# Attention in half layers, with the causal zeros put in by GpSimd after the exponential

## The chip, the cores and the metric

The kernel runs on one core of a Trainium2 chip. Its time is the device time of one launch in microseconds (us); lower is better. The engines are TensorE (PE, with its weight loads shown apart as PEld), VectorE (DVE), ScalarE (ACT), GpSimd (POOL), and SyncE (SP), which here only issues DMAs. Each engine works through its own instructions in order and waits on semaphores for the others.

## The reference

The input is a batch of 16 sequences, 256 positions of 256 features. Three parts follow one another:

```python
# part x: 16 heads of 64, with a given bias per head, added twice
scores = einsum('bhqd,bhkd->bhqk', qh / sqrt(64), kh) + bias + graph_attn_bias
x = layernorm(softmax(scores) @ vh @ wo + bo + x)
# part a (causal, keys from x) and part b (not causal, keys from ctx): 16 heads of 16
energy = einsum('bhsk,bhtk->bhst', Q, K)
lengths = sum(energy[:, :, 0, :] != 0, axis=-1)
energy = where(cols >= lengths, -inf, energy)
if causal: energy = where(cols[None, :] > cols[:, None], -inf, energy)
z = softmax(energy / sqrt(16)) @ V
x = layernorm(x + z)
# part f: two 256x256 layers with a relu, residual, layernorm
```

## The kernel before

All four parts of different sequences are interleaved: a text table, SCHEDULE, gives the order of some 190 steps of one round, each with a lag in sequences (`a.Bt3:1` works on the sequence before that of `x.sc0`). Every engine walks the same table and executes its share of each step. So a step's place in the table is its place in the queue of every engine that takes part, SP and POOL included.

Part x, for each of 8 pairs of heads p: `x.qk` projects queries and keys, `x.sc` (PE line 1132) makes scores, DVE adds the bias (line 857), `x.ex` is the exponential on ACT (714), `x.rc` the reciprocal of the sums on DVE (865) and the scaling of the ring tile by POOL (642), `x.tn` turns the weights on PE (1145) and ACT copies them to PT (722), `x.wg` multiplies by V. `x.pr` projects (line 1074, as all plain products are), `x.in` turns the next sequence's inputs, for which POOL adds a bias row (633).

Parts a and b, called layers, have 8 pairs of heads each, head p of group 0 with head p of group 1. `q`, `k`: projections; their parts go to DRAM and come back stacked into the tiles QS and KS (SP steps `qs`, `ks`). `first` makes the first row's scores, from which DVE finds the lengths and writes a row "drop" that goes to DRAM and back into KS with `ks`. `A0` to `A7`: scores with queries as rows (lines 1255 and 1258), only to find each row's maximum on DVE (979). `mT` transposes all maxima in one go (1282), DVE copies them (991), SP stores them (step `mT`) and loads them as a row of QS (step `mx`). `Bt0` to `Bt7`: the same scores turned, keys as rows, with drop and maximum in the product (1294); ACT takes the exponential into PT (735). `Bw0` to `Bw3`: each multiplies two pairs by V (1317), `z` turns the result back, DVE divides and normalises; `n` finishes the norm.

In the causal layer, minus 1e30 is added above the diagonal by small bf16 products of `pick` with `mask_q` in `A` (1266) and with `mask_k` in `Bt` (1300): eight of them to a pair in each.

PSUM has four slots of two banks. A score step takes a whole slot, other steps one bank; they go round the four slots in the order of the table, and a step waits until the previous holder of its slot was read, by DVE for `x.sc` and `A`, by ACT for `x.tn` and `Bt`. PT has four buffers, used in turn by all `x.tn` and `Bt` ("common ring").

Of the kernel before, what the change touches and what calls it, by code (L numbers as in the profile page):

```python
# [44 lines left out]
x.sc0 x.ex0 x.n:1 x.v1 b.v:3 a.T:1 b.mx:3 b.Bt0:3 b.Bt1:3 x.rc0 x.sc1 b.Bt2:3 a.q:1 b.Bt3:3 b.Bw0:3 b.Bt4:3  # L45
b.Bt5:3 a.k:1 b.Bw1:3 b.Bt6:3 a.n:2 b.Bt7:3 x.qk2 a.qs:1 a.first:1 b.Bw2:3 x.ex1 b.Bw3:3 x.qk3 x.tn0 x.rc1
x.v2 a.len:1 b.z:3 x.tn1 x.v3 x.sc2 x.ex2 x.sc3 x.wg0 x.rc2 x.wg1 a.ks:1 b.n:3 x.ex3 a.v:1 x.qk4 x.rc3 f.T:3
x.qk5 a.A0:1 a.A1:1 x.tn2 a.A2:1 a.A3:1 x.tn3 a.A4:1 a.A5:1 a.A6:1 x.sc4 x.wg2 x.wg3 a.A7:1 x.sc5 x.ex4 x.rc4
b.ld:2 f.h:3 x.qk6 x.ex5 a.mT:1 x.rc5 x.pr0 b.T:2 a.mx:1 x.tn4 f.o:3 x.qk7 x.tn5 b.cT:2 b.q:2 x.sc6 a.Bt0:1
x.ex6 x.sc7 x.rc6 x.wg4 x.ld:-1 x.wg5 f.n:3 a.Bt1:1 f.st:3 a.Bt2:1 b.k:2 a.Bt3:1 a.Bw0:1 a.Bt4:1 a.Bt5:1  # L50
# [1359 lines left out]
```

## Time and profile before

| | us |
|---|---|
| median of 3 runs (lowest, highest) | 1638.04 (1632.12, 1638.35) |
| the profiled execution | 1636.0 |
| its span, first to last instruction | 1634.2 |
| PE busy | 1472.3 (90%) |
| DVE busy | 1133.0 (69%) |
| ACT busy | 941.3 (58%) |
| POOL busy | 390.2 (24%) |

Busy time of PE is modelled: products overlap, so the distance between starts tells more than the durations. A round of the table takes 92.1 us in the middle of the run: the two-product group of line 1282 stands at 809.70 us in one round and at 901.78 in the next. Filling and draining of the pipeline stand at the two ends of the span.

### The profile page before, as it was taken

The page shows a single profiled execution, that of the slowest core. Times are in us where ns is not written, and L with a number is a line of the kernel's source. Part 1 is how long each engine was busy: PE and PEld are TensorE (multiplying, and loading weights), DVE is VectorE, ACT ScalarE, POOL GpSimd, SP SyncE. Part 2 cuts the span into 40 slices and gives each one's busy share as a digit, 9 for nine tenths or more (in the row PEclk, how much of TensorE's full clock was granted, in tenths as well). Part 3 has the DMA queues.
Part 4 walks back from the last instruction along what each step waited for, and adds up shares of the span by engine and source line. Part 5 has one row for each costly group of instructions (what it writes and reads, how often), then busy time and mean ns, then how long its engine had stood idle before and what let it go on. Part 6 is the DMA issues. An engine that isn't in the chain of part 4 may idle for free.

```text
span 1634.2 us, 38316 instructions
## 1 busy us (share of the span) xinstructions
PE 1472.3 (90%) x14360; PEld 1190.1 (73%) x14360; DVE 1133.0 (69%) x3474; ACT 941.3 (58%) x2221; POOL 390.2 (24%) x761
## 2 busy tenths in 40 slices
PE   3979999999999999999999999999999999978545
PEld 2767777878787787878787787878778787866333
DVE  2345567778867677878867676877867777867563
ACT  3757565655565765656566665666566665643202
POOL 2322221323222221322223221322223222310000
PEclk9989999999999999999999999999999999988765
DMA  5252453443445353443444353434444343323120
GB/s 174 92 161 87 131 174 103 124 124 107 125 138 151 106 159 109 132 118 109 138 137 151 106 159 97 126 113 121 149 138 151 106 141 109 119 82 117 48 85 8
DMA packets 156533, 197.02 MB, mean 121 GB/s; under 512 B 12336, under 2 KB 149312, under 8 KB 150080
## 3 DMA queue, kind: packets, MB, share of 16 engines
q1 hardware_dynamic: 156352, 194.57, 39.6%
q8 instruction: 118, 1.93, 0.5%
q14 instruction: 63, 0.52, 0.1%
HBM read 138.69 MB, written 55.57 MB: 119 GB/s over the span
## 4 chain that ended last, share of the span: by engine, by line
PE 62%; DVE 18%; DMA 7%; ACT 6%; issue 4%; POOL 1%; SPq 1%; DVEq 0%; POOLq 0%; ACTq 0%
PE SC L1074 26%; PE SC L1317 5%; PE SC L1294 5%; PE SC L1132 5%; DVE neg_max L979 5%; PE SC L1145 5%; PE SC L1160 4%; ACT ring L714 3%; PE SC L1255 3%; DMA KS<-scratch 3%; PE SC L1266 2%; PE SC L1258 2%; ACT PT L735 1%; PE SC L1300 1%; DVE tmp L1005 1%
## 5 line engine op out<-in xcount | busy, mean ns | idle before, releaser
L642 POOL TENSOR_SCALAR ring<-ring,rec 128x256 f32<-128x256 f32 x512 | 251.9, 510 | 683.2 <-DVE rec L865 683.2
L979 DVE TENSOR_REDUCE neg_max<-SC 128x3 f32<-128x384 f32 (+1 forms) x512 | 283.3, 618 | 32.9 <-PE SC L1266 18.5
L714 ACT ACTIVATE ring<-ring,low 128x256 f32<-128x256 f32 x512 | 253.3, 498 | 59.5 <-DVE low L857 59.5
L735 ACT ACTIVATE PT<-SC 128x768 f32<-128x768 f32 (+1 forms) x256 | 223.5, 917 | 71.0 <-PE SC L1294 53.9
L857 DVE CUSTOM_DVE_ANT_0 ring<-SC,ring 128x256 f32<-128x256 f32 x512 | 183.8, 419 | 44.6 <-DMA ring<-in_fside 27.7
L722 ACT ACTIVATE PT<-SC 128x1024 f32<-128x1024 f32 x128 | 129.6, 1025 | 97.4 <-PE SC L1145 96.9
L650 POOL TENSOR_SCALAR veps<-mv 128x2 f32<-128x2 f32 x64 | 30.7, 480 | 480.8 <-DVE mv L829 480.8
L1294 PE MATMUL SC<-QS,KS 50*128 50x256 f32 (+3 forms) x1024 | 128.4, 332 | 16.9 <-DMA QS<-max_scratch 12.8
L1132 PE MATMUL SC<-KT,QT 64*128 64x256 f32 x1024 | 139.3, 395 | 0.0
L1145 PE MATMUL SC<-ident,ring 128*128 128x128 f32 x1024 | 133.2, 275 | 2.4 <-POOL ring L642 2.0
L1160 PE MATMUL SC<-PT,V 128*64 128x256 f32 x1024 | 129.2, 390 | 3.8 <-ACT PT L722 3.6
L1294 PEld LDWEIGHTS SC<-QS,KS 64*128 64x128 f32 (+1 forms) x1024 | 88.6, 192 | 58.5 <-issue 51.5
L1317 PE MATMUL SC<-PT,V 128*32 128x256 f32 (+1 forms) x2048 | 123.5, 365 | 5.3 <-ACT PT L735 5.3
L698 ACT ACTIVATE QT<-SC,bq_col 128x256 f32<-128x256 f32 x128 | 60.2, 471 | 117.4 <-PE SC L1074 117.4
L1145 PEld LDWEIGHTS SC<-ident,ring 128*128 128x128 f32 x1024 | 113.2, 141 | 6.9 <-issue 2.6
L1132 PEld LDWEIGHTS SC<-KT,QT 64*128 64x128 f32 x1024 | 91.9, 188 | 18.2 <-issue 10.3
L1160 PEld LDWEIGHTS SC<-PT,V 128*64 128x64 f32 x1024 | 66.8, 137 | 51.8 <-issue 11.8
L714 ACT ACTIVATION_READ_ACCUMULATOR ring<-ring,low 128x1 f32 x512 | 97.1, 190 | 0.0
L727 ACT ACTIVATE ctx_T_hi<-SC 128x256 fp32r<-128x256 f32 x128 | 44.6, 373 | 86.2 <-PE SC L1160 86.2
L1317 PEld LDWEIGHTS SC<-PT,V 128*32 128x32 f32 x2048 | 55.9, 111 | 51.6 <-issue 14.3
L705 ACT ACTIVATE V<-SC 128x512 f32<-128x512 f32 x64 | 37.9, 591 | 94.9 <-PE SC L1074 94.9
L1258 PE MATMUL SC<-KS,QS 64*128 64x256 f32 (+1 forms) x512 | 59.7, 336 | 31.1 <-DMA KS<-scratch 21.8
(195 smaller groups left out, 3849.6 us busy)
## 6 DMA issues: line engine op xcount, KB each, us to landing
ring<-in_fside SPq DMA_DIRECT2D x128, 512.0 KB, 4.1
scratch<-qk_parts SPq DMA_DIRECT2D x192, 256.0 KB, 2.6
QS<-scratch SPq DMA_DIRECT2D x32, 768.0 KB, 5.1
KS<-scratch SPq DMA_DIRECT2D x32, 768.0 KB, 6.6
c_nat<-in_ctx SPq DMA_DIRECT2D x32, 256.0 KB, 4.6
x_nat<-in_x SPq DMA_DIRECT2D x16, 256.0 KB, 3.4
out<-xb SPq DMA_DIRECT2D x16, 256.0 KB, 2.1
ring<-in_w0q SPq DMA_DIRECT2D x1, 1024.0 KB, 5.2
```

The costliest lines, as they stand in the source:

```text
L642: ins = g.tensor_scalar(s, s, rec0[:, p % NR, a, qh:qh + 1], 1.0, ALU.mult, ALU.mult)
L714: ins = s.activation(s_, s_, ACT.Exp, bias=low[:, p % NR, a, qh:qh + 1], scale=-1.0, accum_out=sums[:, p % NR, a, qh:qh + 1])
L722: s.activation(PTa[:, n % NPT], slot_of((f"x.tn{p}", j)), ACT.Copy).then_inc(exp_done, 1)
L735: s.activation(PTa[:, n % NPT, :, cols], slot_of(pair)[:, :, cols], ACT.Exp, scale=scale)\
L857: ins = v.tensor_tensor_reduce(out=s, in0=w[:, a, qh * S:(qh + 1) * S], in1=s, scale=-2.0, scalar=3.0e38, op0=ALU.add, op1=ALU.min, accum_ ...
L979: v.tensor_reduce(out=neg_max[:, 0:blocks, NP * gr + p], in_=w[:, gr, 0:blocks * width] .rearrange("p (h t) -> p h t", h=blocks), axis=AX. ...
L1074: ins = t.matmul(dst, a, b, start=start and k == 0, stop=stop and k == len(terms) - 1)
L1132: ins = t.matmul(w[:, a, qh * S:(qh + 1) * S], QT0[r, p % 2, qh * P:(qh + 1) * P], KT0[r, p % 2, :], start=True, stop=True)
L1145: ins = t.transpose(w[:, a, kh * S + qh * P:kh * S + (qh + 1) * P], ring[:, p % NR, a, qh, kh * P:(kh + 1) * P], ident[:, :])
L1160: ins = t.matmul(w[r, 0:S], V0[:, kh, 2 * p + a, :], PTa[:, n % NPT, a, kh * S:(kh + 1) * S], start=kh == 0, stop=kh == 1, tile_position=( ...
L1294: ins = t.matmul(scores_t[:, gr, kh * S:(kh + 1) * S - lo], KS1[r, p, kh * P:(kh + 1) * P], QS1[r, p, lo:S], start=True, stop=m == "b")
L1317: ins = t.matmul(w[r:r + 32, lo:S], V1[:, kh, NP * gr + 2 * u + c // 2, :], PTa[:, n[c // 2] % NPT, gr, kh * S:(kh + 1) * S - lo], start=k ...
```

## The change

Layers are cut in halves of four pairs. `mT`, `mx`, `qs` and `ks` exist once per half (`mT0`, `mT1` and so on), with semaphores of their own; `A4` now waits only for the second half of QS and KS, and `Bt0` only for the maxima of the first four pairs. The mask products of `Bt` are gone. In their place POOL has the step `sm`: after the exponential of a causal pair it puts zeros above the diagonal of PT, and `Bw` of the causal layer waits for POOL (causal_done) and not for ACT. `mask_q` in `A` stays. The table is written anew.

```diff
-a.Bw1:1 a.Bt6:1 a.Bt7:1 b.qs:2 x.ex7 b.first:2 a.Bw2:1 x.rc7 b.ks:2 x.in:-1 a.Bw3:1 b.len:2 a.z:1 x.tn6 x.tn7
-x.wg6 b.A0:2 b.A1:2 x.wg7 b.A2:2 x.qk0:-1 b.A3:2 b.A4:2 x.pr1 b.A5:2 b.A6:2 x.v0:-1 b.A7:2 x.qk1:-1 x.ln
-b.mT:2
+x.rc7 b.ks0:2 x.wg4 a.Bw1:1 a.Bt4:1 a.sm4:1 f.n:3 x.wg5 a.Bt5:1 a.sm5:1 a.Bt6:1 a.sm6:1 f.st:3 a.Bt7:1 a.sm7:1
+b.A0:2 b.qs1:2 b.A1:2 b.ks1:2 a.Bw2:1 b.A2:2 x.qk0:-1 x.tn6 b.A3:2 x.tn7 b.A4:2 x.qk1:-1 b.mT0:2 b.A5:2 b.A6:2
+b.mx0:2 x.sc0:-1 x.ex0:-1 x.sc1:-1 a.Bw3:1 b.A7:2 x.wg6 x.wg7 b.v:2 x.rc0:-1 x.ex1:-1 b.Bt0:2 b.mT1:2 a.z:1
...
-                sp.dma_start(KS1[loaded].bitcast(F32), stacked[n % 2, 1]).then_inc(stacks_in, 16)
+                sp.dma_start(KS1[loaded, half].bitcast(F32), stacked[n % 2, 1, :, half]).then_inc(stacks_in[g], 16)
...
+            def causal(m, j, p):
+
+                n = pairs[f"a.Bt{p}", j]
+                pool.wait_ge(exp_done, n + 1)
+                w = PTa[:, n % NPT].rearrange("p g (h q) -> p g h q", h=2)[:, :, :, 0:P]
+                g.affine_select(out=w, in_=w, compare_op=ALU.is_ge, fill=0.0, base=0, pattern=[[0, 2], [0, 2], [1, P]],
+                                channel_multiplier=-1).then_inc(causal_done, 1)
...
-                if p == 0:
+                if p % 4 == 0:
                     n = layer("first", m, j) + 1
-                    pe.wait_ge(stacks_in, 16 * STACK_LOADS * n)
-                    pe.wait_ge(drop_in, 32 * n)
+                    pe.wait_ge(stacks_in[p // 4], 16 * STACK_LOADS * n)
+                    pe.wait_ge(drop_in[p // 4], 32 * n)
...
                     for gr in range(2):
                         r = rows_of(gr, 1)
                         ins = t.matmul(scores_t[:, gr, kh * S:(kh + 1) * S - lo], KS1[r, p, kh * P:(kh + 1) * P],
-                                       QS1[r, p, lo:S], start=True, stop=m == "b")
-                    if m == "a":
-                        for e in range(2):
-                            for gr in range(2):
-                                r = slice(HP * gr, HP * gr + HP)
-                                ins = t.matmul(scores_t[:, gr, kh * S:kh * S + HP * (e + 1)],
-                                               pick[r, HP * (1 - e):HP * (1 - e) + P],
-                                               mask_k[r, HP * (1 - e):P], start=False, stop=e == 1)
+                                       QS1[r, p, lo:S], start=True, stop=True)
...
-                pe.wait_ge(exp_done, n[1] + 1)
+                if m == "a":
+                    pe.wait_ge(causal_done, NP * j + 2 * u + 2)
+                else:
+                    pe.wait_ge(exp_done, n[1] + 1)
```

PE before, from the last causal turn (`a.Bt7`: 1294 with its masks 1300) to `a.Bw2` (1317); line 1217 between them is `b.first`:

```order
L1294 MATMUL SC<-QS,KS 128x256 [waits work_free3,work_free2]
L1294 MATMUL SC<-QS,KS 128x256
L1300 MATMUL SC<-mask_k,pick 128x64 x2
L1300 MATMUL SC<-mask_k,pick 128x128 x2
L1294 MATMUL SC<-QS,KS 128x128 x2
L1300 MATMUL SC<-mask_k,pick 128x64 x2
L1300 MATMUL SC<-mask_k,pick 128x128 x2
L1217 MATMUL SC<-K,Q0blk 128x256 [waits exp_done,k1_ready,q0blk_ready]
L1217 MATMUL SC<-K,Q0blk 128x256
L1317 MATMUL SC<-PT,V 32x256 [waits exp_done]
```

PE now, at the same place (line 1313 is the turn, 1277 `b.A`, 1332 `Bw`):

```order
L1313 MATMUL SC<-QS,KS 128x256 [waits work_free5,work_free4]
L1313 MATMUL SC<-QS,KS 128x256
L1313 MATMUL SC<-QS,KS 128x128 x2
L1277 MATMUL SC<-KS,QS 128x256 [waits exp_done,drop_in0,stacks_in0]
L1277 MATMUL SC<-KS,QS 128x256 x3
L1277 MATMUL SC<-KS,QS 128x256 [waits exp_done]
L1277 MATMUL SC<-KS,QS 128x256 x3
L1332 MATMUL SC<-PT,V 32x256 [waits exp_done,causal_done]
L1332 MATMUL SC<-PT,V 32x256 x3
```

A causal turn is four products where it was twelve, `b.A0` and `b.A1` stand between `a.Bt7` and `a.Bw2`, and `a.Bw2` waits for POOL.

POOL before, the stretch of `x.rc6`, `x.rc7`, `x.in` and the causal layer's norm:

```order
L642 TENSOR_SCALAR ring<-ring,rec 128x256 [waits rec0_ready]
L642 TENSOR_SCALAR ring<-ring,rec 128x256 x3
L642 TENSOR_SCALAR ring<-ring,rec 128x256 [waits rec0_ready]
L642 TENSOR_SCALAR ring<-ring,rec 128x256 x3
L633 TENSOR_TENSOR x_nat<-x_nat,rows 128x256 [waits work_full6]
L633 TENSOR_TENSOR x_nat<-x_nat,rows 128x256
L650 TENSOR_SCALAR veps<-mv 128x2 [waits stats_ready]
```

POOL now (651 is the scaling, 642 the bias row, 659 the new step `sm`; the last row is `sm4` to `sm7`):

```order
L659 AFFINE_SELECT PT<-PT 128x4x128 [waits exp_done] x2
L651 TENSOR_SCALAR ring<-ring,rec 128x256 [waits rec0_ready]
L651 TENSOR_SCALAR ring<-ring,rec 128x256 x3
L642 TENSOR_TENSOR x_nat<-x_nat,rows 128x256 [waits work_full4]
L642 TENSOR_TENSOR x_nat<-x_nat,rows 128x256
L651 TENSOR_SCALAR ring<-ring,rec 128x256 [waits rec0_ready]
L651 TENSOR_SCALAR ring<-ring,rec 128x256 x3
L659 AFFINE_SELECT PT<-PT 128x4x128 [waits exp_done] x4
```

The four new operations of the second half stand behind both scalings and the bias row.

## Rows read from the trace of the kernel before

**Rows 1.** One stretch: us; busy of PE, PEld, DVE, ACT, POOL; clock, DMA

```profile
765.00:856.00 91.00, 88.42 (x890) 71.51 (x889) 68.88 (x213) 57.21 (x136) 23.99 (x46) 1.00 0.44 130
```

**Rows 2.** PE's waits, 401 to 1311 us: us in total, times, longest

```profile
PE SC L1258 <- DMA KS<-scratch: 7.2, 10, 1.7
PE SC L1294 <- DMA QS<-max_scratch: 6.8, 10, 0.8
PE SC L1329 <- ACT z_raw L756: 4.7, 10, 0.5
PE SC L1258 <- DVE x_nat L879: 4.6, 10, 0.5
```

**Rows 3.** PE's timeline, two causal turns: start, us, operation

```profile
872.85 0.38 PE L1294 MATMUL SC<-QS,KS 64*128 64x256 f32 x2
873.07 0.26 PE L1300 MATMUL SC<-mask_k,pick 64*128 64x64 bf16 x4
873.14 0.31 PE L1294 MATMUL SC<-QS,KS 64*128 64x128 f32 x2
873.28 0.26 PE L1300 MATMUL SC<-mask_k,pick 64*128 64x64 bf16 x4
873.35 0.37 PE L1294 MATMUL SC<-QS,KS 64*128 64x256 f32 x2
```

**Rows 4.** PE's timeline, turns of the other layer and what follows

```profile
817.04 0.51 PE L1294 MATMUL SC<-QS,KS 64*128 64x256 f32 x4
817.48 0.38 PE L1074 MATMUL SC<-T_hi,w1q_hi 128*128 128x256 f32 x1
...
820.50 0.74 PE L1294 MATMUL SC<-QS,KS 64*128 64x256 f32 x8
821.17 0.39 PE L1074 MATMUL SC<-T_hi,w1k_hi 128*128 128x256 f32 x1
```

**Rows 5.** PE's timeline: maxima turned, and the first turn after them

```profile
809.70 0.38 PE L1282 MATMUL SC<-ident,neg_max 128*16 128x128 f32 x2
810.01 1.13 PE L1132 MATMUL SC<-KT,QT 64*128 64x256 f32 x8
...
815.34 0.74 PE L1294 MATMUL SC<-QS,KS 64*128 64x256 f32 x8 [0.71 <-DMA QS<-max_scratch]
```

**Rows 6.** POOL's groups by line: busy us, mean ns; idle before

```profile
L642 POOL TENSOR_SCALAR ring<-ring,rec 128x256 f32<-128x256 f32 x512 | 251.9, 510 | 683.2 <-DVE rec L865 683.2
L633 POOL TENSOR_TENSOR x_nat<-x_nat,rows 128x256 f32<-128x256 f32 x32 | 22.6, 729 | 0.1
L611 POOL TENSOR_SCALAR_AFFINE_SELECT pick<-pick 64x192 bf16<-64x192 bf16 x2 | 0.7, 340 | 0.3
L600 POOL TENSOR_SCALAR_AFFINE_SELECT ident<-ident 128x128 f32<-128x128 f32 x1 | 0.3, 292 | 0.2 <-POOL ident L599 0.2
```

**Rows 7.** DVE's groups by line

```profile
L857 DVE CUSTOM_DVE_ANT_0 ring<-SC,ring 128x256 f32<-128x256 f32 x512 | 183.8, 419 | 44.6 <-DMA ring<-in_fside 27.7 <-PE SC L1132 16.1
L924 DVE TENSOR_TENSOR qk_parts<-SC,qk_parts 128x512 fp32r<-128x512 f32 x32 | 22.1, 692 | 79.7 <-ACT K L751 79.7
L991 DVE CAST rows<-SC 16x256 fp32r<-16x256 f32 x32 | 13.0, 405 | 1.5 <-PE SC L1282 1.5
L1009 DVE SCALAR_TENSOR_TENSOR xa<-tmp,mask,x_nat 128x256 f32<-128x256 f32 x32 | 21.9, 684 | 1.1
L1009 DVE SCALAR_TENSOR_TENSOR xb<-tmp,mask,xa 128x256 f32<-128x256 f32 x32 | 15.5, 485 | 1.1
```

**Rows 8.** Timeline of DVE, SP and PE: lengths, drop rows, `b.A0`

```profile
881.49 0.42 DVE L933 TENSOR_SCALAR_CACHE_REDUCE tmp<-SC 128x256 f32<-128x256 f32 x1 [3.87 <-PE SC L1217]
...
883.45 0.29 SPq L536 DMA_DIRECT2D drop_scratch<-rows  x1
...
886.80 0.52 SPq L555 DMA_DIRECT2D KS<-drop_scratch  x2
...
889.44 0.74 PE L1258 MATMUL SC<-KS,QS 64*128 64x256 f32 x8 [0.46 <-DMA KS<-scratch]
```

More of the change, by code:

```diff
@@ L44 @@
 SCHEDULE = """
[L45 to L50, printed above, removed]
-a.Bw1:1 a.Bt6:1 a.Bt7:1 b.qs:2 x.ex7 b.first:2 a.Bw2:1 x.rc7 b.ks:2 x.in:-1 a.Bw3:1 b.len:2 a.z:1 x.tn6 x.tn7
-x.wg6 b.A0:2 b.A1:2 x.wg7 b.A2:2 x.qk0:-1 b.A3:2 b.A4:2 x.pr1 b.A5:2 b.A6:2 x.v0:-1 b.A7:2 x.qk1:-1 x.ln
-b.mT:2
+a.A4:1 x.ex4 a.mT0:1 a.A5:1 x.sc5 x.rc4 x.wg0 x.wg1 f.h:3 a.mx0:1 x.ex5 x.rc5 x.wg2 x.wg3 a.Bt0:1 a.sm0:1
+a.Bt1:1 a.sm1:1 x.tn4 b.T:2 f.o:3 x.qk7 x.tn5 b.cT:2 b.q:2 a.Bw0:1 a.Bt2:1 a.sm2:1 a.A6:1 a.Bt3:1 a.sm3:1
+b.qs0:2 x.ld:-1 a.A7:1 b.k:2 x.sc6 x.sc7 a.mT1:1 a.mx1:1 b.first:2 x.ex6 x.ex7 x.pr0 x.rc6 x.in:-1 b.len:2
+x.rc7 b.ks0:2 x.wg4 a.Bw1:1 a.Bt4:1 a.sm4:1 f.n:3 x.wg5 a.Bt5:1 a.sm5:1 a.Bt6:1 a.sm6:1 f.st:3 a.Bt7:1 a.sm7:1
+b.A0:2 b.qs1:2 b.A1:2 b.ks1:2 a.Bw2:1 b.A2:2 x.qk0:-1 x.tn6 b.A3:2 x.tn7 b.A4:2 x.qk1:-1 b.mT0:2 b.A5:2 b.A6:2
+b.mx0:2 x.sc0:-1 x.ex0:-1 x.sc1:-1 a.Bw3:1 b.A7:2 x.wg6 x.wg7 b.v:2 x.rc0:-1 x.ex1:-1 b.Bt0:2 b.mT1:2 a.z:1
+x.qk2:-1 b.Bt1:2 b.mx1:2 b.Bt2:2 x.pr1 b.ld:1 b.Bt3:2 b.Bw0:2 x.rc1:-1 b.Bt4:2 b.Bt5:2 b.Bw1:2 x.ln b.Bt6:2
+b.Bt7:2 x.v0:-1 x.v1:-1 a.n:1 x.n a.T b.Bw2:2 x.tn0:-1 x.qk3:-1 x.tn1:-1 a.q a.k x.sc2:-1 a.qs0 x.sc3:-1
+x.ex2:-1 x.rc2:-1 a.first b.Bw3:2 a.ks0 x.qk4:-1 b.z:2 x.ex3:-1 x.qk5:-1 x.v2:-1 x.tn2:-1 x.rc3:-1 a.len a.v
+a.qs1 b.n:2 a.ks1 x.v3:-1 a.A0 a.A1 a.A2 x.tn3:-1 a.A3 x.sc4:-1 f.T:2 x.qk6:-1
 """.split()
@@ L125, in __init__ @@
         self.contexts = [("x.cT" if s == "x.ld" else "b.c1", j) for s, j in self.order if s in ("x.ld", "b.ld")]
-        self.ends = [k for k in self.pairs if k[0][2:] == "Bt7"]
+        self.ends = [[k for k in self.pairs if k[0][2:] == f"Bt{4 * g + 3}"] for g in range(2)]
         self.weighed = [k for k in self.work if k[0][2:] == "Bw3"]
@@ L294, in build @@
         drop = rows1[32:32 + NP]
-        max_row = rows1[0:H, 0, :]
+        max_row = [rows1[0:NP, g, :] for g in range(2)]
         length = sb("length", [P, 2])
@@ L518, in queries @@
                 n = layer("q", m, j)
-                wait_at_least(sp, stacks_in, 16 * STACK_LOADS * (n - 1))
+                for g in range(2):
+                    wait_at_least(sp, stacks_in[g], 16 * STACK_LOADS * (n - 1))
                 sp.wait_ge(qhi_ready, n + 1)
@@ L565, in maxima, with store_maxima @@
+            def store_maxima(m, j, g):
+                wait_read(sp, (f"{m}.mT{g}", j))
+                sp.dma_start(max_scratch[layer("first", m, j) % 2, g], max_row[g].bitcast(F32)).then_inc(max_stored[g], 16)
+            def maxima(m, j, g):
+                n, half = layer("first", m, j), slice(4 * g, 4 * g + 4)
+                sp.wait_ge(max_stored[g], 16 * n + 16)
                 for gr in range(2):
[L566 to L567 removed]
+                    sp.dma_start(QS1[max_at[gr]:max_at[gr] + 1, half].bitcast(F32),
+                                 max_scratch[n % 2, g, 4 * gr:4 * gr + 4].unsqueeze(0)).then_inc(max_in[g], 16)
```

101 lines of the change are left out of this document (51 added, 50 removed).

## The prediction, made before the changed kernel ran

> **What bounds the kernel now.** I read the busy times by stage first. In a middle stretch of 91 us PE is busy for 88.4, DVE for 68.9, ACT for 57.2, POOL for 24.0, at full granted clock [rows 1]. So PE sets the pace and a round (92.1 us) is the sum of PE's work and the few places where PE waits. Next I read these waits, over ten rounds: 7.2 us for the stacked keys ahead of `b.A0`, 6.8 for the maxima ahead of `b.Bt0`, 4.7 for the last `z_raw` ahead of `z`, 4.6 for DVE while it is full of `b.A` maxima: 23.3 us, 2.33 a round [rows 2]. Nothing on POOL or in the masks is waited for. A change can gain by taking work off PE, or up to 2.3 us a round by taking away these waits; it loses by a new wait. I work by the round, and take 16 rounds for the whole run, since each of the 16 sequences passes through every step once. Filling and draining are left as they are, with 8 us either way in the range, because their waits depend on latencies that I can't add up.
>
> **The mask products, removed.** The starts of two neighbouring causal turns are 0.50 us apart (872.85 to 873.35); each group of four masks holds the next start back by 0.07 (873.07 to 873.14, 873.28 to 873.35) [rows 3]. A turn of the layer without masks takes 0.44 us alone and 0.67 for two, so 0.23 for one more [rows 4]. A causal turn without masks has the same four products with 384 columns in place of 512. The gain per turn is at least the masks' own 0.07 twice, 0.14, and at most 0.50 less 384/512 of 0.23, 0.33. The masks also cost the changes between short and long products around them, so I take 0.30, near the upper end. Eight turns: 2.4 us a round less on PE (range 1.1 to 2.6), 38 us in all.
>
> **The maxima in two parts.** Both layers get one more pair of small transposes. The present pair holds PE for 0.31 us (809.70 to 810.01) [rows 5]; the least is nothing, if it fits in a gap. I take 0.5 for the two layers together: plus 0.5 a round. DVE copies eight rows twice in place of sixteen once, 0.4 us each [rows 7], 0.8 a round on an engine with 22 us to spare.
>
> **The old waits.** From the transposes to the first turn that needs the maxima takes 5.6 us, DRAM and back (809.70 to 815.34, of which PE waited 0.71) [rows 5]. Now `b.Bt0` stands behind `b.A5`, `b.A6`, two `x.sc`, `a.Bw3`, `b.A7`, two `x.wg` and `b.v`, over 7 us of PE's work: this wait goes, and the other three such trips have about 7 us of cover too. `a.z` now comes eight steps behind `a.Bw3`, so its wait goes; so does the DVE one at its old place. Together 0.68, 0.47 and 0.46: minus 1.6 a round. What is late next, I look for in the two stretches below.
>
> **The stretch from `b.k` to `a.Bw2`, where new waits come.** Let t = 0 be the end of `b.k` on PE. PE then does `x.sc6`, `x.sc7`, `a.mT1`, `b.first`, `x.pr0`, `x.in`, `b.len`, `x.wg4`, `a.Bw1` and four turns with `x.wg5`: by the distances of such steps in PE's timeline about 11.1 us, and it stands before `b.A0`.
> DVE has its part of `b.k` (0.7, after ACT's casts, so done at 1.9), two `x.sc` at 4 x 0.36 (183.8 us over 512), the copy of the maxima 0.4 [rows 7], and starts the lengths at 5.1. They take 2.0, up to the store of the drop rows (881.49 to 883.45) [rows 8]. The add for `x.pr0` has the shape of a 0.69 [rows 7], and at t = 7.9 POOL gets the sums of `x.rc6`.
> First new wait: from the start of the lengths to `b.A0` takes 7.95 us today (881.49 to 889.44): store, 3.3 us until the loads of the drop rows go out (886.80), and their landing [rows 8]. That would be t = 13.0. The key load is halved, but the trip of the drop rows isn't, so I take off 0.8 only: `b.A0` starts at 12.2, a wait of 1.1, where today it is 0.72.
> Second: POOL does `x.rc6`, four of 0.46 to 0.51, the bias row, two of 0.73, and `x.rc7` [rows 6]: 5.2 us from 7.9, to 13.1. Only then come `sm4` and `sm5`, which stood ready since ACT ended their exponentials at about 10.3 and 11.5. An `sm` has 512 elements a partition. Select operations take 292 ns for 128 columns and 340 for 192 [rows 6], which goes on to 0.58 us for 512; two scalings of 256, the nearest operation of real length, take 1.02, and two of the two-input kind 1.46. I take 0.65, nearer the select rows since these are the same operation. `sm5` ends at 14.4. PE has done `b.A0` and `b.A1` at 12.8 and waits 1.6 us with `a.Bw2` at its head; behind it stand `b.A2`, `x.qk0`, and all of the next part. So the new waits are 2.7 where 0.72 was: plus 2.0 a round.
>
> The Trainium skill (GPSIMD Engine Reference, section 3.1, Elementwise) gives about 1.8 cycles an element at 1.2 GHz as the best of a tight loop on this engine, 768 ns for 512 elements, ahead of dispatch. By the slope of the two select rows, 0.75 ns an element, the trace doesn't agree, though those are short operations on other shapes. By the page's figure as an estimate of `sm`, the two in the chain would end some 0.3 us later, 5 us in all.
>
> **The stretch from `b.A0` to `a.z`.** Here DVE is the fuller one. It has eight `b.A` maxima, now with two `x.sc` between them, a copy, two parts of `x.wg` and `b.v`: some 15 us against PE's 15. The old order had `x.sc0` after all of them. A `b.A` or `x.sc` waits for a slot that DVE frees. I put 0.3 us a round for this, between nothing and the price in the rival below. `x.sc0` also needs the bias load, now asked for only at `x.tn6`, some 6 us ahead; were it late, DVE would stand and the same rival would come true.
> POOL's 128 selects, 83 us in all, are otherwise hidden: `a.Bw0`, `a.Bw1` and `a.Bw3` come 7 us or more behind their `sm`. SP gets 8 more DMAs a layer; it is idle for most of a round, and the half loads go out earlier than they are needed.
>
> Sum of a round: -2.4 + 0.5 - 1.6 + 2.0 + 0.3 = -1.2. Sixteen of these are -19 us on a profiled execution of 1636.0, which is 2 under the median of 1638.04: 1617 us.
>
> **Rivals.**
> *The new wait is not there.* If POOL gets to `x.rc6` earlier than by my walk, or PE comes to `a.Bw2` later, all waits go: -2.4 + 0.5 - 2.3 = -4.2 a round, 67 us, 1569. For it: 1.6 us is the end of a long chain of small terms, and halving the loads could give the first wait back. Against it: `sm4` stands behind 5.2 us of POOL work whatever the walk says. 0.17, with all between.
> *The masks cost PE only their own spacing.* Weight loads of the turns would then show, and the round has -1.1 in place of -2.4: 21 us more, 1638. For it: the 0.07 in rows 3; against it: 0.23 for a whole unmasked turn in rows 4. 0.10.
> *DVE becomes the limit between `b.A0` and `a.z`.* 1.5 to 2 us more a round in place of 0.3, where two `x.sc` (1.4 each) and eight maxima meet, 1636 to 1644. For it: some 15 us against 15. Against it: 22 us of DVE idle time in the round, part of it just ahead. 0.13.
> *Slower: the select is slow on POOL, and `a.Bw2` waits for it.* `sm4` and `sm5` stand one behind the other ahead of `a.Bw2`, so each 0.1 us of an `sm` beyond 0.65 costs 0.2 a round, 3.2 in all. At the two-input price, 1.46, it is 26 us: 1643. It decides from about 1.25 us (no gain left) and is slower by over half a per cent from 1.55. For it: a pattern of three dimensions, and neighbours on the memory; the same DVE operation takes a mean of 684 ns on `xa`, where POOL's bias row runs beside it, and 485 on `xb` [rows 7]; 1.46 times 684/485 is 2.06, which gives 1617 + 45 = 1662. Against it: select rows at 292 and 340. 0.10.
> The Trainium skill (GPSIMD Engine Reference, section 1, Specifications) says that POOL shares its memory interfaces with DVE and that DVE instructions with two SBUF inputs contend. By that rule the two L1009 rows agree, and the selects can slow DVE too.
>
> **How the numbers follow.** The forecast (1602 to 1630) has 0.50, the rivals 0.17, 0.10, 0.13 and 0.10. Half a per cent (8 us) is about what a measurement of this kernel tells from no change. Faster by more: 0.50 + 0.17 and a few hundredths of the masks' and DVE's cases, 0.70. Within it, 1630 to 1646: most of the masks' and DVE's cases and half of the slow select, 0.17. Slower: 0.13. The range leaves out the end of the first rival below 1582 and the slow select above 1645.
>
> **What would show it.** No line of mask products in the turns, and neighbouring causal turns 0.17 to 0.25 us apart; 128 selects at 0.58 to 1.0 us; among PE's waits a new one of `Bw` for POOL of 1 to 2 us, once a round, and `b.A0` waiting for a DMA about 1 us; the wait for QS from the maxima gone; rounds of about 91 us (92.1 less 1.2). It is wrong if the round is under 89 or over 92, if `Bw` waits for POOL less than 0.5 or more than 3, or if DVE's score reads are what PE waits for most.

## The result, and the profile after

The changed kernel takes 1575.01 us (median of 4 runs, 1572.54 to 1577.3) against 1638.19 of the kernel before: ratio 0.9614, 95% interval 0.9597 to 0.9631. That is 63 us less, where 21 less were forecast, and below the range. The profiled execution took 1572.54, its span is 1570.8 (before 1634.2).

The page after, four rows: TensorE's busy time, the new selects, and the two loads that were halved (KB each, us from issue to landing). Before, these loads had 768 KB and took 6.6 us (KS) and 5.1 us (QS).

```profile
PE 1432.2 (91%) x13400; PEld 1161.0 (74%) x13400; DVE 1156.5 (74%) x3522; ACT 955.0 (61%) x2221; POOL 469.3 (30%) x886
...
L659 POOL TENSOR_SCALAR_AFFINE_SELECT PT<-PT 128x512 f32<-128x512 f32 x128 | 80.7, 648 | 32.7 <-ACT PT L752 30.1
...
QS<-scratch SPq DMA_DIRECT2D x64, 384.0 KB, 3.2
KS<-scratch SPq DMA_DIRECT2D x64, 384.0 KB, 4.1
```

PE's waits after, over the same 910 us as [rows 2] (us, times, longest):

```profile
PE SC L1313 <- DMA QS<-max_scratch: 9.9, 11, 1.4
PE SC L1313 <- DVE ctx_T_lo L889: 5.5, 11, 0.5
PE SC L1332 <- POOL PT L659: 5.3, 8, 1.6
PE SC L1115 <- DMA x_nat<-in_x: 4.0, 6, 0.9
PE SC L1115 <- DMA c_nat<-in_ctx: 1.5, 2, 0.7
```

All four waits of [rows 2] left their places and five others came, of nearly the same sum: the whole list has 26.4 us in ten rounds, where that of the kernel before has 28.4 (the 23.3 of [rows 2] and three smaller waits of 5.1). So the waits alone explain 2 us of the 28 that ten rounds gained. One whole round, measured between the same step of two rounds, says it better. The view is that of [rows 1], one row for each kernel: before, changed, and three that are told of below (masks back on PE; selects in the old order; the best version).

```profile
797.24:889.44 92.20, 89.45 (x896) 72.54 (x897) 69.97 (x218) 57.83 (x138) 23.98 (x46) 1.00 0.42 127
```
```profile
771.86:861.13 89.27, 87.08 (x836) 70.69 (x836) 71.97 (x221) 58.90 (x137) 28.92 (x55) 1.00 0.45 132
```
```profile
821.50:911.78 90.28, 88.89 (x903) 72.56 (x901) 70.94 (x220) 59.00 (x137) 24.12 (x46) 1.00 0.43 131
```
```profile
796.89:888.76 91.87, 87.53 (x834) 70.81 (x832) 69.90 (x217) 57.65 (x138) 29.11 (x54) 1.00 0.44 128
```
```profile
856.15:943.75 87.60, 86.83 (x839) 70.74 (x837) 71.20 (x219) 58.61 (x137) 28.94 (x54) 1.00 0.46 135
```

Of each row, the first number after the stretch is the round, the second PE's busy time, and their difference is PE's idle time: 2.75, 2.19, 1.39, 4.34 and 0.77 us. The granted clock is 1.00 (2.4 GHz) in all five. In several of the experiments below it is lower, as is said there.

Where the 63.4 us of span went, by the start of the causal layer's `first` products of sequence 0 and of sequence 15:

| | span start to sequence 0 | 15 rounds | sequence 15 to the end |
|---|---|---|---|
| before | 112.7 | 1360.5 | 160.9 |
| changed | 112.4 | 1312.5 | 145.9 |
| changed, masks back on PE | 112.9 | 1328.8 | 145.0 |
| old order, selects | 112.1 | 1360.2 | 160.0 |
| late `x.rc7`, early `a.mT1` | 111.8 | 1307.7 | 145.0 |
| the same, early `x.ld` (best) | 112.5 | 1291.7 | 144.2 |

So 48 us came out of the rounds (forecast 18 for 15 of them) and 15 out of the drain, the time from the last sequence's causal layer to the end (forecast none). With the masks back on PE the drain is as short, so it isn't theirs.

The stretch that the prediction walked through, in the changed kernel's round where `b.k` ends on PE at 846.51. From PE's timeline to its end (`x.in`, `a.Bt4`, `a.Bt5` and `a.Bt6`, `a.Bt7`, `b.A0`):

```profile
853.02 0.66 PE L1115 MATMUL SC<-ident,x_nat 128*128 128x128 f32 x4 [0.50 <-DMA x_nat<-in_x]
...
856.87 0.45 PE L1313 MATMUL SC<-QS,KS 64*128 64x256 f32 x4 [0.56 <-DMA QS<-max_scratch]
...
858.26 0.68 PE L1313 MATMUL SC<-QS,KS 64*128 64x256 f32 x8
859.43 0.44 PE L1313 MATMUL SC<-QS,KS 64*128 64x256 f32 x4 [0.50 <-DVE ctx_T_lo L889]
859.80 0.74 PE L1277 MATMUL SC<-KS,QS 64*128 64x256 f32 x8
```

and POOL's, from `x.rc6`:

```profile
854.52 1.83 POOL L651 TENSOR_SCALAR ring<-ring,rec 128x256 f32<-128x256 f32 x4 [8.50 <-DVE rec L882]
856.32 1.59 POOL L642 TENSOR_TENSOR x_nat<-x_nat,rows 128x256 f32<-128x256 f32 x2
857.89 2.01 POOL L651 TENSOR_SCALAR ring<-ring,rec 128x256 f32<-128x256 f32 x4
859.86 2.40 POOL L659 TENSOR_SCALAR_AFFINE_SELECT PT<-PT 128x512 f32<-128x512 f32 x4
```

POOL reached `x.rc6` 8.0 us behind `b.k` (forecast 7.9). But PE had three waits of 0.50, 0.56 and 0.50 us ahead of `b.A0`, which starts at 13.3 (forecast 12.2) and waits for nothing. `a.Bw2` starts at 14.6 (forecast 14.4) after 0.59 us for POOL (forecast 1.6).

### The profile page after: what moved, and what is told of

The parts are those of the page before. It is cut to its first block, busy times and chain, and to the rows that moved or that the text cites. A ratio compares the mean times of both kernels' runs of the same rounds, so it can differ in the third digit from the quotient of the medians.

```text
span 1570.8 us, 37039 instructions
## 1 busy us (share of the span) xinstructions
PE 1432.2 (91%) x13400; PEld 1161.0 (74%) x13400; DVE 1156.5 (74%) x3522; ACT 955.0 (61%) x2221; POOL 469.3 (30%) x886
## 4 chain that ended last, share of the span: by engine, by line
PE 74%; DVE 7%; DMA 6%; POOL 5%; ACT 3%; issue 2%; SPq 2%; DVEq 0%; POOLq 0%; ACTq 0%
PE SC L1093 32%; PE SC L1164 8%; PE SC L1179 6%; PE SC L1332 6%; PE SC L1151 5%; PE SC L1313 4%; PE SC L1274 3%; POOL ring L651 3%; PE SC L1277 3%; DMA scratch<-qk_parts 2%; PE SC L1344 2%; PE SC L1115 2%; PE SC L1285 2%; DVE ring L874 1%; DMA max_scratch<-rows 1%
## 5 line engine op out<-in xcount | busy, mean ns | idle before, releaser
L731 ACT ACTIVATE ring<-ring,low 128x256 f32<-128x256 f32 x512 | 253.4, 499 | 92.2 <-DVE low L874 92.2
L1164 PE MATMUL SC<-ident,ring 128*128 128x128 f32 x1024 | 137.8, 278 | 0.4 <-POOL ring L651 0.4
L1332 PE MATMUL SC<-PT,V 128*32 128x256 f32 (+1 forms) x2048 | 126.7, 366 | 10.7 <-POOL PT L659 8.7
L1151 PE MATMUL SC<-KT,QT 64*128 64x256 f32 x1024 | 130.7, 389 | 0.1
L1313 PE MATMUL SC<-QS,KS 50*128 50x256 f32 (+3 forms) x1024 | 102.2, 303 | 25.0 <-DMA QS<-max_scratch 14.9
L1164 PEld LDWEIGHTS SC<-ident,ring 128*128 128x128 f32 x1024 | 114.3, 142 | 13.7 <-issue 6.4
L1313 PEld LDWEIGHTS SC<-QS,KS 64*128 64x128 f32 (+1 forms) x1024 | 73.2, 188 | 65.9 <-issue 50.5
L1151 PEld LDWEIGHTS SC<-KT,QT 64*128 64x128 f32 x1024 | 92.2, 186 | 13.7 <-ACT KT L716 0.9
L667 POOL TENSOR_SCALAR veps<-mv 128x2 f32<-128x2 f32 x64 | 27.1, 423 | 234.6 <-DVE mv L846 233.4
L659 POOL TENSOR_SCALAR_AFFINE_SELECT PT<-PT 128x512 f32<-128x512 f32 x128 | 80.7, 648 | 32.7 <-ACT PT L752 30.1
L1093 PE MATMUL SC<-T1x_hi,w0q_hi 128*128 128x256 f32 x256 | 84.0, 328 | 2.7 <-DVE T2x_lo L835 2.7
L1274 PE MATMUL SC<-KS,QS 64*128 64x128 f32 (+3 forms) x512 | 78.8, 340 | 5.5 <-DMA KS<-scratch 3.1
```

The costliest lines, as they stand in the source:

```text
L731: ins = s.activation(s_, s_, ACT.Exp, bias=low[:, p % NR, a, qh:qh + 1], scale=-1.0, accum_out=sums[:, p % NR, a, qh:qh + 1])
L1093: ins = t.matmul(dst, a, b, start=start and k == 0, stop=stop and k == len(terms) - 1)
L1151: ins = t.matmul(w[:, a, qh * S:(qh + 1) * S], QT0[r, p % 2, qh * P:(qh + 1) * P], KT0[r, p % 2, :], start=True, stop=True)
L1164: ins = t.transpose(w[:, a, kh * S + qh * P:kh * S + (qh + 1) * P], ring[:, p % NR, a, qh, kh * P:(kh + 1) * P], ident[:, :])
L1313: ins = t.matmul(scores_t[:, gr, kh * S:(kh + 1) * S - lo], KS1[r, p, kh * P:(kh + 1) * P], QS1[r, p, lo:S], start=True, stop=True)
L1332: ins = t.matmul(w[r:r + 32, lo:S], V1[:, kh, NP * gr + 2 * u + c // 2, :], PTa[:, n[c // 2] % NPT, gr, kh * S:(kh + 1) * S - lo], start=k ...
```

## Experiments

All ratios are to the kernel before, run on the same chip, with 95% intervals. "Round" is the distance of the same step between two rounds in mid-run.

**Masks back on PE, new order and half layers kept.**

```diff
-                                       QS1[r, p, lo:S], start=True, stop=True)
+                                       QS1[r, p, lo:S], start=True, stop=m == "b")
+                    if m == "a":   # the mask products of before
...
-                if m == "a":
-                    pe.wait_ge(causal_done, NP * j + 2 * u + 2)
```

> The changed kernel (halves, new order) with the mask products put back into the causal turns on PE, no select on POOL, Bw waiting for ACT again. Theory 1 (the mask term of the prediction is right, 2.4 us of PE's work a round, and what was wrong is the sum of the waits): 16 x 2.4 = 38 us slower than the changed kernel, less the 0.5 us a round that Bw waits for POOL there, so about +30 us, near 1605. Theory 2 (the round of the changed kernel is held by other waits, and PE's work is partly hidden by them): less than +18 us, under 1593.

1589.28 us, 0.9684 (0.9655 to 0.9712). Round 90.3. Half layers and the new order give 49 us by themselves, the masks' move 14 more. PE's waits over 910 us:

```profile
PE SC L1317 <- DMA QS<-max_scratch: 9.6, 8, 1.9
PE SC L1281 <- DMA KS<-scratch: 1.5, 3, 0.9
```

**Selects alone, in the old order with whole layers.** The kernel before, without the mask products of `Bt`, and each `a.Bt` followed by its `a.sm` in the table.

> The kernel before with this one part of the change: the mask products of the turns gone, zeros put in by POOL right behind each causal turn in the old order, layers whole. Theory 1 (parts add up; in the old order a.Bw2 and a.Bw3 have first and x.in as cover): 38 us less than before, about 1600, with Bw waiting for POOL under 0.5 us a round. Theory 2 (the select needs the new order): Bw0, which stands right behind Bt3, waits for POOL and its queue 1 us or more a round, and the gain is under 20 us: above 1618.

1634.35 us, 0.9963 (0.9948 to 0.9978). Round 91.9. PE's busy time fell by 1.92 us a round as it does in the new order (88.89 to 87.08, 1.81), but its idle time rose by 1.59. Its four longest waits:

```profile
PE SC L1263 <- DMA KS<-scratch: 8.1, 10, 1.5
PE SC L1299 <- DMA QS<-max_scratch: 7.4, 10, 0.8
PE SC L1079 <- DVE ctx_T_lo L877: 5.8, 10, 0.6
PE SC L1318 <- POOL PT L647: 5.2, 10, 0.5
```

The last two are new beside [rows 2]. The eight causal turns with their masks take 4.91 us of PE's timeline before and 4.46 in the new order with the masks back on PE; without masks they take 2.56 in the changed kernel. Yet from `a.Bt0` to `b.first` the old order goes from 11.0 to 10.7 us only: ACT has eight pair exponentials of about 0.76, `x.ex6` and casts in that stretch, is busy for 9.2 of the 10.7 us, and PE runs into it.

**`x.ex6` and `x.rc6` moved out of that stretch**, to ahead of `x.ex7`, in the old order: once with the selects, once in the kernel before.

> Old order, whole layers, selects on POOL (as in the run e2_select_old_order), with x.ex6 and x.rc6 moved from the middle of the causal turns to behind the last of them, ahead of x.ex7. Theory 1 (the masks' 2.4 us a round were not gained in the old order because ACT is full there: eight exponentials, two casts and x.ex6 in 10.7 us of PE's turns): with 2 us of ACT work out of the stretch the turns close up and 1 us a round or more is gained on e2, -15 us or more, unless x.tn6 then waits; the wait of Bw for POOL goes down too. Theory 2 (the old order is bound by another chain, over the key load ahead of b.A0): the wait for KS grows by what the turns gain, within 5 us of e2.

> The control: the kernel before, with its masks on PE, and the same move of x.ex6 and x.rc6. Theory 1: with the masks PE is nearly full in the turns, so at most 6 us faster than before, and it may be slower by x.tn6's wait. Theory 2: as slow or slower.

1660.1 us, 1.0133 (1.0098 to 1.0167), and 1675.75, 1.0216 (1.0173 to 1.026). Both lose: the `z_raw` wait goes to 16.3 and 17.1 us in ten rounds. But between the two the masks are worth 15.6 us, where they were worth 4 to 6 with `x.ex6` in its place. With ACT's work out of the stretch, PE's saving shows. (In both, the granted clock was at 1.2 GHz for 3.4 us in many of the rounds, about equally often, so the 15.6 between them stands.)

**Half layers in the old order**, halves side by side (`a.mT0 a.mT1` where `a.mT` was, and so on).

> All the code of the change, but the old order of the table, with the two halves of each step (qs, ks, mT, mx) side by side, and each select behind its turn. Theory 1 (halves cost PE 0.6 us a round and gain only by the order): 5 to 12 us slower than the run with selects in the old order and whole layers. Theory 2 (halves gain by themselves, since the first turn and the first scores wait only for half the load): not slower than that run, and the drain (last first-score product of layer b to the end) shorter by 3 us or more.

1696.33 us, 1.034 (1.0314 to 1.0367): 62 slower than the selects alone. Its waits are for the readers of other steps' slots (ACT's PT copies ahead of a plain product 10.5, DVE's `qk_parts` ahead of a turn 10.1, `T_lo` 8.4). `mT1` takes a bank of its own, so every later step of the table meets another of the four slots than before. The two kernels that follow take this apart.

**The old order and whole layers, with the slots shifted alone**: the selects' kernel with the maxima turned into two banks in place of two halves of one.

```diff
-                w = wait_work_free(pe, use)
                 for qh in range(2):
-                    ins = t.transpose(w[0:H, qh * P:(qh + 1) * P], neg_max[:, qh, :], ident[:, :])
+                    use = f"{m}.mT{qh}", j
+                    w = wait_work_free(pe, use)
+                    filled(t.transpose(w[0:H, 0:P], neg_max[:, qh, :], ident[:, :]), use)
```

> e2_select_old_order (old order, whole layers, selects on POOL) with the maxima turned in two banks in place of one, the two query halves apart; no DMA, no half layer added. It shifts every later step by one bank in the round of PSUM slots, twice a round, as the split mT does. Theory 1 (the run with halves in the old order lost its 62 us to slots held by other steps): +35 us or more on e2, and PE's waits name readers of foreign steps (ACT's turned copy, DVE's T_lo and qk_parts). Theory 2 (the halves' own DMAs and transposes cost it): under +12 us.

1706.1 us, 1.0411 (1.037 to 1.0453): 72 us lost, with the same order on every engine and nearly all rounds at full clock. The edit also cuts DVE's copy of the maxima in two (0.27 us each for one of 0.41), far less than the 5 us that a round grew. PE's waits are those of the halves in the old order (ACT PT 13.1, `T_lo` 10.3, `qk_parts` 10.1).

**Half layers in the old order without the shift**: both halves' maxima turned into one bank.

> The kernel before with the selects and with both half layers in the old order of work, but the maxima of both halves are turned into one bank of one slot as before, so that the round of the four PSUM slots stays exactly the old one (the second half's transposes come with the first's; keys, queries, maxima and their DMAs are still in halves). Theory 1 (the halves' own cost is small, and the 62 us that halves lost in the old order came from the shifted round of slots): near the select kernel in the old order, 1634, or below by what earlier loads give: 1620 to 1645, and PE's waits for KS and for QS under half of 7 to 8 us in ten rounds. Rival (halves cost by themselves, by more DMAs and more small transposes and copies): over 1660.

1631.43 us, 0.9958 (0.9943 to 0.9972), round 92.1. PE's waits:

```profile
PE SC L1094 <- DVE ctx_T_lo L888: 5.8, 10, 0.6
PE SC L1278 <- DVE x_nat L895: 5.4, 10, 0.5
...
PE SC L1318 <- DMA QS<-max_scratch: 3.7, 10, 1.0
```

The wait for KS is off the list and that for the maxima is halved, and yet it is only 3 us faster than the selects alone, which the intervals don't tell from nothing: the others took over. Halves by themselves cost nothing and bring next to nothing; the drain stays at 160.1 us.

**The new order with the slots shifted**: the changed kernel with the two products of `first` in a bank each.

> The changed kernel, with the two products of the first row's scores in a bank each instead of two halves of one bank, which moves the round of the four PSUM slots on by one bank a layer; the order of the work is untouched. Theory 1 (the new order gains largely because its steps and the slots that they meet fit together): 30 us or more over the changed kernel, 1605 or above, with PE waiting for readers of slots (ACT PT, DVE T_lo, DVE qk_parts) that are absent now. Rival (the new order gains by the halved loads and by its spread of work, whichever slot a step meets): under 1590.

1701.06 us, 1.0403 (1.0353 to 1.0453): 126 us over the changed kernel, round 99.1, with nothing moved on any engine. The size is far past the "30 or more", and not all of it is waiting: in the round from 879.40 to 977.76 PE is idle for 9.2 us, 7.0 more than in the changed kernel's round, and busy for 89.2, 2.1 more, at a granted clock of 0.98. The readers are others than I named:

```profile
PE SC L1329 <- DVE low L874: 27.9, 9, 3.1
PE SC L1091 <- DVE neg_max L994: 13.2, 9, 1.5
```

**What the cut into halves lets the new order do.** Once the second layer's `qs0` and `ks0` come only behind `a.sm7`; once the maxima are taken whole (`A5` to `A7` ahead of `mT0`, `mT1` and `mx1` beside `mT0` and `mx0`).

> The changed kernel with b.qs0 and b.ks0 (the loads of the first half of QS and KS) moved to their latest place, between a.Bt7 and b.A0, where whole layers would have to load. Theory 1 (what halving buys is that b.A0 can stand right behind a.Bt7): b.A0 waits for the key load, some 5 us a round more, less what the present wait and Bw2's takes: +45 to +70 us. Theory 2 (halved loads buy little): under +15 us.

> The changed kernel with the maxima of both layers made whole again in the new order: A5, A6 and A7 stand ahead of mT0 and mT1, and mx1 behind mx0, the turns where they are. Theory 1 (the half maxima matter in the drain, where nothing covers the trip, and little in the rounds, where 6 to 7 us of PE work do): rounds within 0.5 us, the drain 3 us or more longer, 0 to +10 us in all. Theory 2 (DVE's maxima in one piece hold up PE, as in the old order): rounds 1 us longer or more, +15 us or more.

1660.8 us, 1.0125 (1.0099 to 1.0152), with 6.3 us a round of PE at `b.A0` waiting for KS; and 1750.74, 1.0663 (1.0593 to 1.0732), with PE waiting for DVE's maxima 5.3 us a round (27.3 and 20.5 in nine). The first lost 86 us, more than the 45 to 70 expected, and the second 176, where I expected 0 to 10, or by the rival 15 and more. So this table needs both the early loads and the spread of the maxima. Neither size is the price of waiting alone. The second also meets other slots (two `mT` side by side). And in both the clock fell: it was 0.96 in the round from 847.69 to 943.22 of the first, and 0.97 in that from 804.17 to 905.17 of the second, where PE's busy time is 91.7 us against 87.1 in the changed kernel. In the drain, at about the same clock as the changed kernel's (0.72), the first takes 149.1 us and the second 153.1, where the changed kernel takes 145.9.

**The select as a term.** Done twice on each pair; left out with its wait (the causal mask then isn't applied behind `Bt`); and with `x.rc7` moved from ahead of `b.ks0` to behind `a.sm5`, so that the two late selects don't stand behind it.

> The changed kernel with every select done twice (the second does nothing new), with a wait between. Theory 1 (sm4 and sm5 stand in a row ahead of a.Bw2, as the prediction has it, and the wait there is real lost time): 0.65 us twice more a round, so +1.3 us or a little more a round, +18 to +24 us, near 1596, and the wait of Bw for POOL grows from 0.5 to about 1.8 us a round. Theory 2 (the time lost at Bw2 is caught up, since DVE is fuller than PE in the stretch behind it): under +8 us, although the wait is longer.

> The changed kernel without the selects: POOL does nothing for the mask and Bw of the causal layer waits for ACT; the causal mask is left out of the weights, so the output differs from the reference. Theory 1 (PE waits for POOL about 0.5 us a round in the trace, and no more than that is lost to the selects): 6 to 12 us faster than the changed kernel. Theory 2 (another wait takes the place at once): less than 4 us faster. A rival for the whole study, that the selects slow DVE by sharing its memory ports, would show as more than 15 us.

> The changed kernel with x.rc7 (reciprocal on DVE, 1.8 us of scaling on POOL) moved behind a.sm5, nothing else. Theory 1 (sm5 is late because rc6, the bias row and rc7 stand ahead of it on POOL): the wait of Bw for POOL (0.5 us a round) goes, 5 to 9 us faster than the changed kernel, near 1568, as x.tn7 still has 4 us of cover. Theory 2: x.tn7 then waits for the scaling and it is not faster.

Twice: 1611.57 us, 0.9826 (0.9797 to 0.9854), 37 more than the changed kernel, and the wait at `Bw` grew from 5.3 to 18.1 us in ten rounds:

```profile
PE SC L1336 <- POOL PT L663: 18.1, 10, 2.5
```

That is 1.3 us more a round, or 21 for sixteen. The rest is the clock. A round is 92.3 us long here, PE idle for 3.8 of it and busy for 88.5, 1.4 more than in the changed kernel. Once in each of these rounds, right behind the wait for POOL, the granted clock stands at half (1.2 GHz) for 3.4 us, and the plain products start 0.21 us apart, where at full clock it is 0.12:

```profile
884.71 0.86 PE L1336 MATMUL SC<-PT,V 128*32 128x256 f32 x16 [2.03 <-POOL PT L663]
...
886.55 0.41 PE L1097 MATMUL SC<-T1x_hi,w0q_lo 128*128 128x256 f32 x1
886.76 0.41 PE L1097 MATMUL SC<-T1x_hi,w0q_hi 128*128 128x256 f32 x1
```
```profile
885.90:889.30 3.40, 3.40 (x18) 3.35 (x17) 1.29 (x2) 0.50 (x3) 1.29 (x3) 0.51 0.14 41
```

Left out: 1568.99, 0.9566 (0.9541 to 0.959). `x.rc7` late: 1567.99, 0.9553 (0.9517 to 0.9588), without any wait of `Bw` for POOL. The select is on the path, as forecast, but all it costs is 6 or 7 us (by the intervals, anything from some 3 to 16), and one step's move gives them back.

**Two more moves.** First `a.mT1 a.mx1` ahead of `x.sc6 x.sc7`, against the wait for the maxima at `a.Bt4`. Then also `x.ld`, from behind `b.qs0` to behind `b.q`.

> The changed kernel with x.rc7 behind a.sm5 (as in the run e8_rc7_late) and with a.mT1 and a.mx1 moved ahead of x.sc6 and x.sc7, so that DVE copies the second half's maxima before it reads the two score tiles (2.8 us earlier) and their trip through DRAM is over before a.Bt4. Theory 1: the wait for the maxima at a.Bt4 (1.0 us a round) goes, -10 to -16 us on e8, near 1555. Theory 2 (PE then waits at mT1 for DVE's last maxima, or b.A0 takes the wait over): within 4 us of e8.

> The late x.rc7 and early a.mT1 version (1569) with the load of the next sequence's inputs moved ahead by some nine steps, to behind b.q, because x.in waits about 0.5 us a round for it. Theory (this wait is on the path): 3 to 8 us below 1569, 1561 to 1566, and no wait of PE for x_nat. Rival (the time goes to the next wait, ctx_T_lo or the maximum ahead of a.Bt4): 1567 to 1572.

1569.15 us, 0.9577 (0.9541 to 0.9613): nothing beside the 1568 before it, and the wait for the maxima stayed at 10.3 us. Then 1550.43, 0.9465 (0.9448 to 0.9482): 19 us less, more than the 3 to 8 that I expected, with these waits:

```profile
PE SC L1304 <- DVE ctx_T_lo L880: 5.4, 11, 0.5
PE SC L1268 <- DMA KS<-scratch: 1.4, 3, 0.9
PE SC L1304 <- DMA QS<-max_scratch: 1.0, 3, 0.5
PE SC L1323 <- POOL PT L650: 1.0, 4, 0.3
```

Not only the input's wait went, but that for the maxima too, which the earlier move had not touched. The SP queue shows why. With `x.ld` late, the maxima's transposes being at 848.65 us on PE:

```profile
850.10 0.58 SPq L497 DMA_DIRECT2D x_nat<-in_x  x1
850.72 0.47 SPq L492 DMA_DIRECT2D c_nat<-in_ctx  x1
851.23 2.49 SPq L515 DMA_DIRECT2D scratch<-qk_parts  x3
853.76 0.40 SPq L563 DMA_DIRECT2D max_scratch<-rows  x1
```

and with `x.ld` early, the transposes at 836.28:

```profile
838.08 1.69 SPq L515 DMA_DIRECT2D scratch<-qk_parts  x3
839.81 0.82 SPq L563 DMA_DIRECT2D max_scratch<-rows  x1
```

The maxima's store is issued 5.1 us behind the transposes in the first and 3.5 in the second: it stood in SP's queue behind the input loads and the key parts. DVE's copy of the maxima ended 2.4 us behind the transposes in both. It was SP, not the place of `mT1` on PE, that made `a.Bt4` wait. This version is the fastest of all, 25 us under the changed kernel.

## Why the prediction was wrong

**What held, and how far.** The masks' removal takes PE's work out of the turns, but less than I forecast. Against the kernel before, the eight turns lost 4.91 - 2.56 = 2.35 us, which looks like my 2.4. In one and the same order it is 1.90 (4.46 to 2.56), and PE's busy time says the same in both orders (1.8 and 1.9). The other 0.45 came with the new order while the masks were still on PE. So the term was half a microsecond a round too large, 0.24 a turn and not 0.30, inside its range. The transposes: +0.5 forecast, 0.45 to 1.06, so +0.6. The select: 0.65 us against 648 ns. The place of the new POOL wait, and POOL's times up to it. Masks against selects in the new order came to -1.0 us a round (90.3 to 89.3), where the terms -2.4 and +1.6 gave -0.8. That is luck: it was -1.9 of work and about +1 of waits. The 768 ns that I worked out as an estimate from the Trainium skill (GPSIMD Engine Reference, section 3.1, Elementwise) was 120 ns too high; the trace decides.

**What failed first: the terms for order and waits in the "Sum of a round".** All that isn't mask or select stood there with +0.5 (transposes), -1.6 (old waits), +0.4 (the growth of `b.A0`'s wait, 0.72 to 1.1) and +0.3 (DVE): -0.4 a round. With the masks still on PE, the new order and the halves measured -1.9 (92.2 to 90.3). The waits, which I had at -1.6 + 0.4 + 0.3 = -0.9, fell by 1.4, and all the rest, which I had at +0.5, fell by 0.5 (the table below). So 0.5 of the miss is in the waits and 1.0 in the spacing of steps that I had left unchanged. Three things were off in it.

The new waits that I put in did not come: with masks on PE, KS makes 1.5 us of wait in ten rounds, in the changed kernel it isn't on the list, and no DVE maxima are on either list. The wait for the maxima, which I had "gone", went from `b.Bt0` and came back at `a.Bt4`: I had taken the distance in PE's work for its cover, and not seen what its store stands behind in SP's queue. And three waits of half a microsecond came that the walk left out, for `x_nat`, for the maxima and for `ctx_T_lo`; in the changed kernel they delay PE by 1.56 us ahead of `b.A0`, more than the 1.1 that I had it wait for the keys, and it finds them there; `a.Bw2` then waits for POOL a third of what I had.

The larger part isn't in the list of waits. I summed PE's steps at the spacing of before, and that spacing held small stalls. The table has the distance to the next step's first product, summed over a round: the mean of eight rounds in mid-run at full clock. In brackets stands how much of it are waits that the list books; a wait is counted with the step ahead of the one that waits, so that `len` has the old wait of `z`, and `x.wg` that of `b.A0`. A few matmul records are missing, which can move some tenths between neighbours.

| step | before | masks on PE | changed |
|---|---|---|---|
| `Bt`, masks included | 7.68 (0) | 7.33 (0) | 5.92 (0.50) |
| `Bw` | 7.02 (0) | 8.18 (0.96) | 8.12 (0.90) |
| plain products | 36.63 (0.17) | 36.37 (0.07) | 36.74 (0.39) |
| `A`, both layers | 8.22 (0.47) | 7.80 (0) | 8.06 (0.32) |
| inputs and `xb` turned | 3.18 (0.66) | 2.59 (0.17) | 2.64 (0.18) |
| `x.wg` | 8.29 (0.56) | 7.72 (0) | 7.72 (0) |
| `x.sc` | 8.09 (0.12) | 7.77 (0) | 7.77 (0) |
| `first` | 2.02 (0) | 1.74 (0) | 1.74 (0) |
| `len` | 1.01 (0.47) | 0.37 (0) | 0.37 (0) |
| `z` | 1.81 (0) | 1.58 (0) | 1.58 (0) |
| `mT` | 0.45 (0) | 1.06 (0) | 1.06 (0) |
| the round | 92.19 (2.69) | 90.27 (1.27) | 89.44 (2.32) |

Without the waits, and without `mT`, which got its two extra pairs of transposes, the steps take 89.05 us before and 87.94 with the masks on PE: 1.1 us a round less for instructions that are the same in number and shape. The falls are in `Bt` (0.35), `first` (0.28), `z` (0.23), `x.sc` (0.20), `len` (0.17) and the plain products (0.16), while `Bw` takes 0.20 more. Only their neighbours differ; what it is in a neighbour that makes the distance isn't shown. In the prediction all of them stood at zero.

**What failed second: "Filling and draining are left as they are."** Filling did stay (112.7, 112.4). The drain fell by 15.1 us, and by as much (15.9) with masks on PE, while halves in the old order and selects in the old order left it at 160. So neither halves nor selects do it by themselves; it takes the new order, in which the halves are apart. It isn't the clock either, and hardly PE's work: PE's busy time there is 91.1 and 89.8 us, and its idle time fell by 13.7, at a granted clock of 0.71 and 0.72.

```profile
1473.30:1634.20 160.90, 91.08 (x786) 69.31 (x784) 88.59 (x222) 35.65 (x55) 10.50 (x18) 0.71 0.21 64
```
```profile
1424.90:1570.80 145.90, 89.78 (x710) 68.08 (x710) 89.13 (x224) 33.33 (x52) 15.65 (x26) 0.72 0.23 72
```

In the drain little work of other sequences covers a layer, so much of a layer's chain shows in the time. The chain of waits for the last layer, before:

```profile
1575.85 6.25 DMA KS<-scratch
...
1582.98 5.89 DVE neg_max L979 x10
...
1588.97 3.68 DVE neg_max L979 x6
```

and after:

```profile
1519.45 3.52 DMA KS<-scratch
...
1524.06 4.09 DVE neg_max L996 x7
...
1528.25 0.69 DVE neg_max L996
```

The load on the chain is shorter by 2.7 us, and the chain leaves DVE after 8 maxima and not 16: 4.8 us in place of 9.6. From the first `b.A` (1582.15, 1523.26) to `z` (1609.26, 1545.84) it is 27.1 us before and 22.6 after. The parts of the drain, from `a.first` of the last sequence on, fell from 37.8, 61.3 and 61.8 to 33.5, 55.8 and 56.5. The experiments bear the two parts out: in the new order, with the maxima taken whole the drain is 7.2 us longer (153.1), and with the second layer's first loads late 3.2 (149.1). I had set these aside as "latencies that I can't add up", but the halving could be read off: half of DVE's maxima and half of a 6.6 us load, in each of the last layers.

**The rivals.** "The new wait is not there" (1569, 0.17) was nearest in time, for the wrong reason: the POOL wait is there at a third of its price, and what made the time is the order and the drain. "Masks cost PE only their own spacing" (-1.1) is out by the 1.90, though less clearly than by the 2.4 that I believed in, and its time, 1638, is that of the old order with selects (1634), for a reason I had not seen: ACT bounds that stretch there. "DVE becomes the limit" is out, no such wait. "Slower: the select" is out at 648 ns; doubling it cost 37 us, 2.3 for each of 16 rounds, where my slope (0.2 us a round for each 0.1) gives 1.3. The wait itself did grow by 1.3 a round ((18.1 - 5.3) / 10); the other 1.0 is the clock, which fell to half for 3.4 us behind the longer wait and made PE's own work 1.4 us longer in the round shown. The slope had no term for that.

**The signs I had named.** None came: the round is 89.3 (wrong under 89), the wait of `Bw` for POOL 0.53 (wrong under 0.5), and DVE's score reads aren't waited for. They would have passed this miss, since none looked at the drain, and the round's bound left room for 50 us.

**Neighbours.** I took the change as a sum of edits to an unchanged rest. Four kernels say that it isn't one (before, selects alone, masks back on PE, changed): masks to selects is worth 4 to 6 us in the old order and 14 in the new; halves are worth 3 in the old order, if anything; order and halves together 49, of which 16 are drain.

What stays open: how much of the 32 us in the rounds belongs to the order alone. The new table can't be run with whole layers, and each version that undoes one part of it shifts slots or waits elsewhere. The slot runs show that an order and its slots are one thing: the old order lost 72 us and the new one 126, some of that to the clock, by a shift of one bank a layer. Whether the new order, with the best slots for each, would still beat the old one with its own isn't answered by them.

## What to carry to other kernels

Count the drain apart: a change that shortens a layer's own chain (half loads, half of the maxima ahead of the first use) shows there even where other work hides it in the rounds, and the chain of waits at the end of the trace before has the rows for it. A new order must be judged as a whole, by the waits and also by the spacing of steps that have no wait booked; and where buffers go round in the order of the table, an added or dropped use shifts every later one, so keep their number when you try a part alone. Look at the granted clock of a middle round before you call a difference waiting: a wait that grew can bring a slower clock for the work behind it, and then an added microsecond costs more than itself. If a small transfer is late, look for what stands ahead of it in its queue before you move what feeds it.
